# Attention values and softmax denominators from one TensorE product, the denominators gathered and inverted once per block

## The edit

The values of a head get a ninth column of ones, so that one product gives the values' sum (8 rows) and the denominator (1 row). A group of 32 rows has place for two heads (18 rows), so bank `att` becomes two banks, one for units 0 and 1 and one for units 2 and 3 of a block. ScalarE copies each full bank to SBUF (`keep`). TensorE then makes two products with constant 0/1 matrices from the two copies into a score bank (`gather`): "dn" spreads the denominators over the 128 rows and "num" puts the numerators in order. VectorE takes the reciprocal of the first, in four quarters of 128 columns, and multiplies the second with it. GpSimd copies 9 columns per head in place of a masked copy of 32. A function that nothing calls (`attention_phase`) and its five masks are taken out too, shown here as "...".

```diff
--- before.py
+++ after.py
@@ -72,10 +72,10 @@
 I_AT, I_COLS = pack(INTS)
 CONSTS = [("ident", P, P), ("samehead", P, P), ("headmask", P, H), ("lathead", LAT, LH),
           ("cos", P, T), ("sin", P, T), ("iota", P, E), ("ones", P, P), ("onehot8", P, 8),
-          ("hm4", P, 4), ("on4", P, 4), ("one4", P, 4), ("ones4", P, 4 * 32)]
+          ("hm4", P, 4), ("on4", P, 4), ("one4", P, 4), ("dn0", P, P), ("dn1", P, P), ("num0", P, P), ("num1", P, P)]
 C_AT, C_COLS = pack(CONSTS)
 
-MASKS = [("far", P), ("near", P), ("causal", P), ("band_prev", WINDOW), ("band", P), ("diag8", 8), ("reach", T), ("reached", T), ("window", P + WINDOW), ("windowed", P + WINDOW)] + [
+MASKS = [("diag8", 8), ("reach", T), ("reached", T), ("window", P + WINDOW), ("windowed", P + WINDOW)] + [
     (f"lat{t}", LAT) for t in QUARTERS]
 M_AT, M_COLS = pack([(n, P, c) for n, c in MASKS])
 
@@ -84,9 +84,9 @@
 
     c = np.zeros((P, C_COLS), np.float32)
 
-    def put(name, a):
+    def put(name, a, add=False):
         at, rows, cols = C_AT[name]
-        c[:rows, at:at + cols] = a
+        c[:rows, at:at + cols] = a + add * c[:rows, at:at + cols]
 
     r = np.arange(P)
     put("ident", np.eye(P))
@@ -105,7 +105,13 @@
     put("hm4", (in_group == np.arange(HP)[None, :]) / np.sqrt(np.float32(DH)))
     put("on4", in_group == np.arange(HP)[None, :])
     put("one4", r[:, None] % 32 == DH * ((np.arange(HP)[None, :] + 1) % HP))
-    put("ones4", np.broadcast_to(np.arange(4 * 32)[None, :] % 32 // DH == np.arange(4 * 32)[None, :] // 32, (P, 4 * 32)))
+    row, col = r[:, None], r[None, :]
+    for half in range(2):
+        for n in range(2):
+            own = (row // 32 == col // 32) & (col % 32 // DH == 2 * half + n)
+            at = row % 32 - (DH + 1) * n
+            put(f"num{half}", own & (at == col % DH), add=n > 0)
+            put(f"dn{half}", own & (at == DH), add=n > 0)
     put("onehot8", r[:, None] % 8 == np.arange(8)[None, :])
     m = np.zeros((P, M_COLS), np.float32)
     q, k = r[:, None], r[None, :]
@@ -121,9 +127,8 @@
     allowed["windowed"] = (ahead >= 0) & (ahead < WINDOW)
     for t in QUARTERS:
         allowed[f"lat{t}"] = np.arange(LAT)[None, :] <= (t * P + q) // CHUNK
-    for name, ok in allowed.items():
-        at, _, cols = M_AT[name]
-        m[:, at:at + cols] = np.where(np.broadcast_to(ok, (P, cols)), 0.0, MASKED)
+    for name, (at, _, cols) in M_AT.items():
+        m[:, at:at + cols] = np.where(np.broadcast_to(allowed[name], (P, cols)), 0.0, MASKED)
     return c, m
 
 
...
         def swapped_phase(tag, oT, proj, s_mask, t_mask, prev, rope=False):
 
             NU, LAG = NB * HP, 2
             s_cols = [min(prev, t * P) + P for t in QUARTERS]
             t_cols = [min(P + prev, T - j * P) for j in QUARTERS]
-            K_END = 8 * NU + 8 + LAG + 2
+            LAST_VALUES = 8 + LAG + 2 + 6
+            K_END = 8 * NU + 8 + LAG + 5
 
             def s_step(k):
                 return (k // 8, NT - 1 - k % 8 // 2, k % 2) if k < 8 * NU else None
@@ -883,6 +435,9 @@
 
                 u, i = k // 8, k % 8
                 found = [("bias", u - 1)] if i == 0 and 0 < u <= NU else []
+                done = k - 3 - LAST_VALUES - 8 * (HP - 1)
+                if done >= 0 and done % (8 * HP) == 0 and done // (8 * HP) < NB:
+                    found += [("dn", done // (8 * HP)), ("num", done // (8 * HP))]
                 b = u // HP + 1
                 if u % HP == 2 and b < NB:
                     found += [(n, b) for n in {1: ("q", "qs"), 2: ("k", "ks"), 3: ("v",)}.get(i, ()) if n in proj]
@@ -896,21 +451,22 @@
             S_AT = {use: n for n, use in enumerate(S_USES)}
             T_AT = {use: n for n, use in enumerate(T_USES)}
 
-            (s_full, s_taken, t_full, t_taken, a_ready, b_ready, v_ready, av_step, qk_ready, den_ready,
-             o_done, cleared) = sems(tag, "s_full s_taken t_full t_taken a_ready b_ready v_ready av_step qk_ready "
-                                     "den_ready o_done cleared")
+            (s_full, s_taken, t_full, t_taken, a_ready, b_ready, v_ready, av_step, qk_ready, ones_set,
+             sums_out, cleared) = sems(tag, "s_full s_taken t_full t_taken a_ready b_ready v_ready av_step qk_ready "
+                                       "ones_set sums_out cleared")
             with ExitStack() as c:
                 def pair(name, *shape):
                     return [sb(tag + f"{name}{i}", [P, *shape], F32, c) for i in range(2)]
 
                 qT, kT, a, up, kx = pair("qT", T), pair("kT", T), pair("a", T), pair("up", T), pair("kx", T)
-                v, vx = pair("v", NT, HP, 32), pair("vx", NT, HP, 32)
+                v, vx = pair("v", NT, HP, HP, DH + 1), pair("vx", NT, HP, 32)
+                sums = pair("sums", T)
                 nmax = pair("nmax", NT, P)
                 et = [pair(f"et{h}_", T) for h in range(HP)]
                 tmp = pair("tmp", T) if rope else None
                 rden = sb(tag + "rden", [P, T], F32, c)
                 zero = sb(tag + "zero", [1, T], BF16, c)
-                s_ps, t_ps, att, den = bank[0:3], bank[3:6], bank[6], bank[7]
+                s_ps, t_ps, att = bank[0:3], bank[3:6], bank[6:8]
 
                 def rows(h):
                     return slice(h * 32, (h + 1) * 32)
@@ -981,21 +537,25 @@
 
                             u, j = values_step(k)
                             b, w = u // HP, t_cols[j]
-                            if u % HP == 0 and j == 0:
+                            half = u % HP // 2
+                            if u % 2 == 0 and j == 0:
                                 if b > 0:
-                                    pe.wait_ge(o_done, b)
-                                for o_ps in (att, den):
-                                    pe.matmul(o_ps[:, :], zero[0:1, 0:P], zero[0:1, :], start=True, stop=False, skip_group_check=True)
+                                    pe.wait_ge(sums_out, 2 * b - 1 + half)
+                                pe.matmul(att[half][:, :], zero[0:1, 0:P], zero[0:1, :], start=True, stop=False, skip_group_check=True)
                             pe.wait_ge(v_ready, u + 1)
                             pe.wait_ge(t_taken, T_AT["t", k - 1, 1] + 1)
-                            last = u % HP == HP - 1 and j == NT - 1
                             for h in range(HP):
-                                pe.matmul(att[rows(h), j * P:j * P + w], vx[u % 2][:, j, h, :], et[h][j % 2][:, 0:w], start=False, stop=last,
-                                          skip_group_check=True)
-                            for h in range(HP):
-                                mm = pe.matmul(den[rows(h), j * P:j * P + w], C("ones4")[:, u % HP * 32:(u % HP + 1) * 32], et[h][j % 2][:, 0:w],
-                                               start=False, stop=last, skip_group_check=True)
+                                mm = pe.matmul(att[half][rows(h), j * P:j * P + w], vx[u % 2][:, j, h, :], et[h][j % 2][:, 0:w], start=False,
+                                               stop=(u % 2 == 1 and j == NT - 1), skip_group_check=True)
                             mm.then_inc(av_step, 1)
+
+                        def gather(name, b):
+
+                            o_ps = s_bank((name, b))
+                            pe.wait_ge(sums_out, 2 * b + 2)
+                            for half in range(2):
+                                mm = pe.matmul(o_ps[:, :], C(f"{name}{half}"), sums[half][:, :], start=(half == 0), stop=(half == 1))
+                            mm.then_inc(s_full, 1)
 
                         def turn_maxima(u):
 
@@ -1027,6 +587,8 @@
                             for name, n in extras(k):
                                 if name == "bias":
                                     turn_maxima(n)
+                                elif name in ("dn", "num"):
+                                    gather(name, n)
                                 else:
                                     project(name, n)
 
@@ -1072,12 +634,17 @@
                                 dve.wait_ge(s_taken, S_AT[name, b] + 1)
                                 dve.tensor_tensor(dst[:, :], tmp[0][:, :], tmp[1][:, :], ALU.add).then_inc(qk_ready, 1)
 
+                        def invert(b):
+                            src = full(("dn", b))
+                            for t in QUARTERS:
+                                at = slice(t * P, (t + 1) * P)
+                                d = dve.reciprocal(rden[:, at], src[:, at])
+                            d.then_inc(s_taken, 1)
+
                         def divide(b):
-
-                            dve.wait_ge(av_step, NT * HP * (b + 1))
-                            dve.reciprocal(rden[:, :], den[:, :]).then_inc(den_ready, 1)
-                            dve.wait_ge(den_ready, b + 1)
-                            dve.tensor_tensor(oT[:, b * T:(b + 1) * T], att[:, :], rden[:, :], ALU.mult).then_inc(o_done, 1)
+                            src = full(("num", b))
```

(38 more changed lines are left out.)

393 lines of the change are left out of this document (removed).

## The computation

```python
# first layer: 16 heads of width 8
qkv = x @ W_qkv                                  # split in q, k, v; q and k rotated
scores = einsum('bhtd,bhkd->bhtk', q, k) / sqrt(8)
allowed = (local_ok | key_global | query_is_global) & (rel <= 0)
att = softmax(where(allowed, scores, -inf)) @ v
# second layer, local part: a window of 32 keys up to and with the query
def _local_window_attn(Q, K, V):
    ...
    sc = jnp.einsum('bhnid,bhnjd->bhnij', Qb, Kw) / np.sqrt(D).astype(np.float32)
    sc = jnp.where(mask[None, None], sc, -jnp.inf)
    p = jax.nn.softmax(sc, axis=-1)
    out = jnp.einsum('bhnij,bhnjd->bhnid', p, Vw)
```

## Where the time went without the edit

| | |
|---|---|
| time, median of 3 runs | 5177.26 us (5172.71 to 5179.41) |
| profiled execution | 5177.24 us, span 5175.3 us, granted clock 0.834 |
| TensorE matmul busy | 4276.4 us (83%) |
| VectorE busy | 3453.9 us (67%) |
| ScalarE busy | 2006.9 us (39%) |
| GpSimd busy | 1702.4 us (33%) |

### Its profile

The page is one execution under the profiler, slowest core; times in us unless marked ns, Lnnn a source line. Parts: engine busy times, 40 slices in busy tenths (PEclk is TensorE's granted clock), DMA queues, the critical chain, the costliest instruction groups (busy, mean ns, idle before and its releaser), DMA issues. The chain is left out here.

```text
span 5175.3 us, 69254 instructions
## 1 busy us (share of the span) xinstructions
PE 4276.4 (83%) x22344; PEld 2232.1 (43%) x22344; DVE 3453.9 (67%) x9721; ACT 2006.9 (39%) x4163; POOL 1702.4 (33%) x1574
## 2 busy tenths in 40 slices
PE   7999986689889776878887888875499988998699
PEld 2333332255546434656565665653233322333344
DVE  3444444444434348999999999994488877899311
ACT  1232332222222333444444444443256645665232
POOL 1122200023210003444444444440277747777000
PEclk8999986778875687777778777776699998999799
DMA  1000000000000000000000000000022112221000
GB/s 79 1 1 1 1 1 0 0 1 2 2 2 0 0 5 1 1 1 1 1 1 1 1 1 1 1 1 0 23 65 68 65 41 70 66 65 61 0 6 10
DMA packets 42624, 84.35 MB, mean 16 GB/s; under 512 B 4560, under 2 KB 8656, under 8 KB 41936
## 3 DMA queue, kind: packets, MB, share of 16 engines
q1 hardware_dynamic: 42032, 73.76, 4.5%
q10 hardware_dynamic: 288, 6.73, 0.3%
HBM read 77.85 MB, written 2.62 MB: 16 GB/s over the span
## 5 line engine op out<-in xcount | busy, mean ns | idle before, releaser
L1253 PE MATMUL bank<-a2kT,a2qx 128*128 128x32 f32 (+37 forms) x1024 | 518.1, 659 | 276.8 <-ACT a2ex L1403 273.0
L1380 DVE MATCH_REPLACE8 a2rest<-a2top,a2rest 128x40 f32<-128x40 f32 (+49 forms) x1440 | 600.0, 425 | 0.0
L1524 POOL TENSOR_TENSOR a2ex<-a2ex,a2rest 128x512 f32<-128x512 f32 (+5 forms) x264 | 321.9, 1246 | 814.2 <-ACT a2rest L1414 814.2
L1376 DVE MAX8 a2top<-a2rest 128x8 f32<-128x40 f32 (+49 forms) x1440 | 520.0, 424 | 0.0
L1046 DVE TENSOR_REDUCE a0nmax<-bank 128x1 f32<-128x256 f32 (+3 forms) x512 | 231.5, 487 | 351.5 <-PE bank L970 350.8
L1277 PE MATMUL bank<-a2v,a2et 128*128 128x129 f32 (+10 forms) x2560 | 423.6, 300 | 24.7 <-ACT a2et L1425 24.7
L1253 PEld LDWEIGHTS bank<-a2kT,a2qx 128*128 128x128 f32 x1024 | 248.1, 300 | 410.8 <-issue 334.0
L1425 ACT ACTIVATE a2et<-bank 128x512 f32<-128x512 f32 (+2 forms) x344 | 187.2, 567 | 538.5 <-PE bank L1270 538.4
L1112 ACT ACTIVATE a0et<-bank 128x256 f32<-128x256 f32 (+3 forms) x512 | 196.2, 434 | 498.4 <-PE bank L976 498.3
L1277 PEld LDWEIGHTS bank<-a2v,a2et 128*128 128x128 f32 (+10 forms) x2560 | 341.8, 195 | 101.9 <-ACT a2et L1425 47.2
L2212 POOL TENSOR_TENSOR mfbu<-mfdtu,mfbs 128x1024 f32<-128x1024 f32 x128 | 299.3, 2351 | 132.0 <-DVE mfhs L2248 107.7
(11 more groups left out here) (457 smaller groups left out, 8924.9 us busy)
## 6 DMA issues: line engine op xcount, KB each, us to landing
mfbs<-mfb_rows SPq DMA_DIRECT2D x128, 256.0 KB, 3.2
mbbs<-mbb_rows SPq DMA_DIRECT2D x128, 256.0 KB, 3.1
wts<-w_dram ACTq DMA_DIRECT2D x1, 5995.0 KB, 19.0
xT<-xT_dram SPq DMA_DIRECT2D x1, 2048.0 KB, 25.4
out_dram<-t8xn SPq DMA_DIRECT2D x8, 256.0 KB, 2.3
mask<-masks_dram SPq DMA_DIRECT2D x1, 1076.0 KB, 20.9
cst<-consts_dram SPq DMA_DIRECT2D x1, 794.0 KB, 18.8
f_wi<-ints_dram ACTq DMA_DIRECT2D x1, 576.0 KB, 3.7
```

What stands on the lines that cost most here:

```text
L1253: pe.matmul(s_ps[k][:, at:at + w], qx[X % 2][:, n, :, :].rearrange("p h q -> p (h q)"), kT[X // NG % 2][:, 0:w], start=True, stop=False, s ...
L1376: dve.max(top[p][:, r, n, :], tile_of(rest[p], k, at, i)).then_inc(found, 1)
L1380: dve.match_replace(left, top[p][:, r, n, :], left, TAKEN).then_inc(replaced if r < ROUNDS - 1 else taken, 1)
L1524: pool.tensor_tensor(ex[X % 2][:, at], ex[X % 2][:, at], rest[X % 2][:, at], ALU.subtract).then_inc(kept, 1)
```

## Forecast, written ahead of the run

The prediction took TensorE to bound both attention phases and summed -150 + 30 + 5 + 15 + 2 = -98 us, giving 5082 us, 8 times in 10 between 5045 and 5125 us.

## On the chip

The kernel now needs 1.7% less time.

The changed kernel takes 5087.01 us (median of 4 runs, 5085.84 to 5087.94), beside 5177.99 us for the kernel before in the same session: a ratio of 0.9826, 95% interval 0.9809 to 0.9843, so 91 us or 1.7% faster. The prediction, 5082 us, is 5 us off.

What follows compares the result with a forecast made beforehand.

Steps and rivals of the forecast that it cites:

- TensorE bounds both phases: Both attention phases: TensorE is the limit; ScalarE waits for its scores in the first, TensorE is 92% busy in the second.
- the denominator products are worth 150 us of the 163 us: Both attention phases: removing the four denominator products after every four value products saves 150 us of 163 us busy.
- The gather's price: End of each 512-token block: four new full 512-column products, 64 in all at 0.6 us, about 40 us.
- the gather is partly hidden by a wait that exists anyway: Block ends: numerator product runs under the reciprocal, hiding half the new products in an existing stall; 30 us charged.
- VectorE's maxima and ScalarE's exponentials would then hold TensorE up: Shortened value steps: maxima and exponentials end later than TensorE's own work in some of 128 steps, costing 15 us.
- All that the change adds (gather, copies, later maxima, clearing): Attention phases: added costs of 30 us gather, 5 us ScalarE copies, 15 us later maxima and exponentials, 2 us buffer clearing.
- The clock: Both attention phases: less dense work could drop the clock by a fifth, returning some 200 us, kernel about 5,280 us.

## Review

### Why the total was right and its largest terms were not

The measured gain of 91 us came out because the 1,024 denominator products (2,048 matmul instructions) left TensorE's order, where they were worth about 100 us. The gather took 34 to 40 us of that back, and a higher granted clock in the two phases gave 22 to 26 us, most likely through a shorter wait per block. A table of the two attention phases, from their lengths and granted clocks in the profiled executions. The clock's part is worked out as length x (1 - clock), an upper bound, since it takes all work at half clock to run at half speed. "Neither" leaves out the denominator products and the reciprocal:

| kernel | both phases us | clock, first / second | the clock's part us | the rest us |
|---|---|---|---|---|
| before | 1187.9 | 0.96 / 0.84 | 105 | 1083 |
| changed | 1103.5 | 0.97 / 0.86 | 83 | 1020 |
| before, no denominator products | 1084.5 | 0.95 / 0.85 | 98 | 986 |
| changed, value products twice | 1171.0 | 0.98 / 0.95 | 37 | 1134 |
| before, no reciprocal | 1085.3 | 0.98 / 0.97 | 26 | 1059 |
| changed, no reciprocal | 1041.6 | 0.97 / 0.95 | 39 | 1002 |
| changed, half of the gather | 1089.0 | 0.95 / 0.91 | 72 | 1017 |
| before, neither | 991.6 | 0.98 / 0.94 | 35 | 956 |

The last column prices the products at 1083 - 986 = 97 us and 1059 - 956 = 103 us, and doubled value products at 114 us. The gather with its copies and waits costs 1020 - 986 = 34 us, or 46 us without a wait to hide under. The measured sum is thus -97 + 34 - 22 (clock) - 7 (phases untouched) = -92 us. The clocks have only two places. Added up in steps of 1 us, the clock's part is 106 us before, 81 us in the changed kernel and 101 us without the denominator products alone, and the sum is -98 + 40 - 26 - 7 = -91 us.

- **That TensorE bounds both phases** held. Leaving out the denominator products alone shortened the phases by 103 us while TensorE's busy time fell by 104 us.
- **That the denominator products are worth 150 us of the 163 us that TensorE is busy with them** was the step that failed. It took a group's busy time and allowed 13 us for overlap; the worth was about 100 us. Groups of TensorE overlap their neighbours at both ends: beside 1.06 us of value products a denominator group shown as 1.04 us moved the next product by 0.86 us, and one shown as 0.83 us by 0.64 us, and the narrower the products the larger the share. With the denominator products alone left out the whole kernel took 5084.6 us, 93 us less; had they been worth 150 to 163 us, it would have taken about 5,020. With the reciprocal left out in both, leaving them out as well gained 88 us.
- **The gather's price, 64 products at 0.6 us each,** was too low. It came from a row of 96 projections of the same shape, 57.1 us busy, read as 96 products. But a product in 4-byte floats is two matmul instructions in these rows, so the 96 projections were 48 products, at 1.19 us each, and the 64 gather products have 128 instructions and take 63.5 us, 0.99 us each. The prediction had 40 us for them, called half of it hidden and still charged 30.
- **That the gather is partly hidden by a wait that exists anyway** held. A block spends 3.70 us in the gather and waits 1.71 us behind it, where it waited 2.62 us before in the first phase and 3.40 us in the second: 2.8 and 2.0 us net, 38 us for 16 blocks at most. All that the change adds (gather, copies, later maxima, clearing) was put at 30 + 5 + 15 + 2 = 52 us; it is 34 to 40 us. The copies were not measured by themselves.
- **That VectorE's maxima and ScalarE's exponentials would then hold TensorE up, 15 us in all,** came only in part. TensorE's waits for the maxima apart from those at block ends went from 17.4 to 23.6 us in the first phase (35.7 us less 7 waits of 2.62 us before) and stayed at 12.5 and 12.7 us in the second (36.3 us less 7 waits of 3.40 us before). Its waits for the exponentials stayed under 3 us in each phase.
- **The clock** was named as the way to lose the gain, by less dense work. With the denominator products alone out, the first phase ran at 0.95 in place of 0.96 and the second at 0.85 in place of 0.84, so little was lost that way. Denser work did raise it: with the value products doubled in the changed kernel the second phase ran at 0.95 in place of 0.86. The price that the prediction gave this way, some 200 us for a clock lower by a fifth, was also too small: phases of 1,100 us then take a quarter longer, 275 us.
- **The clock's gain, 22 to 26 us,** was not in the sum. TensorE's wait at a block end fell from 2.6 to 1.7 us in the first phase and from 3.4 to 1.7 us in the second. In the kernel before the clock fell after every one of those waits, for 3 to 6 us in the first phase and 17 to 21 us in the second. In the changed kernel it fell after 2 of 7 in the first phase; in the second it fell after 6 of 7, five times for 7 to 10 us and once for 58 us. That the reciprocal's wait lowers the clock in the kernel before is shown by taking it away: without the reciprocal, which spares some 40 us in waits and phase ends, the kernel became 108.5 us faster, the second phase's clock rose from 0.84 to 0.97, and no block end lowered it. That the length of the wait decides is less firmly shown. With half of the gather left out the wait is 2.6 us in both phases. The clock then fell at 6 of 7 block ends in the first phase, as the length says (0.95 in place of 0.97). In the second it fell at all 7, for 3 to 10 us, well under the 17 to 21 us after waits of 3.4 us but not clearly longer than after those of 1.7 us; and there was no stretch of 58 us, so that the phase ran at 0.91 in place of 0.86. That stretch costs the changed kernel up to 29 us, in the one execution that was profiled, and its cause is open.

The errors cancel, and that the total came within 5 us is luck: 53 us too much for the products, against 12 to 18 us too much for the costs, 22 to 26 us of clock and 7 us in phases that the change does not touch. The cause of the last is open. The latent stage took 421.7, 421.8, 419.2 and 415.0 us in the four kernels built on the one before and 403.1, 403.8, 404.6 and 402.8 us in the four built on the changed one, at clocks of 0.67 to 0.69 against 0.71 to 0.72, with the same instructions in it. The experts' stage, also unchanged, took between 313.5 and 324.6 us in the eight.

### What to carry to other kernels

Price a group of matmuls that is to go by the distance between the starts of its neighbours with and without it, not by its busy time, and count how many instructions one product has before dividing a row by its count. Where TensorE bounds a phase, look for waits that repeat, and measure them in each phase: here one wait per block, of 2.6 us in the first phase and 3.4 us in the second, came to 42 us by itself, and taking the reciprocal behind it away gained 108.5 us, most of it by the clock, so VectorE's reciprocal, 3.4 us per block, was worth as much as 1,024 products. Work that a change adds on TensorE next to such a wait is cheaper than its busy time: the 63.5 us of gather products, with their copies, cost 34 to 40 us.

### What the runs showed of the hardware

- The granted clock reacts to waits much shorter than a phase: after 2.62 us without matmuls it was 0.50 a few us later, and groups of the same shape took 1.64 us in place of 1.06. In the kernel before it was back within 3 to 6 us after waits of 2.6 us in the first phase, and only after 17 to 21 us after waits of 3.4 us in the second, whose products are also narrower. With half of the gather left out, and waits of 2.6 us in both phases, it was back within 3 to 4 us four times and 17 us twice in the first, and within 3 to 10 us in the second.
- The clock can stay low in dense work. For 58 us near the end of the changed kernel's second phase it was 0.50 with TensorE busy 54.8 us of it; the kernel with half of the gather ran at 0.95 in the matching 58 us.
- VectorE's reciprocal costs the same in four quarters of 128 columns (3.39 us from first to last) as in one piece of 512 (3.35 us).
